# High parts of two weight matrices: rounded on the way in by DMA engines instead of by ScalarE

### Which function is being tuned?

```python
def _L0_ffn_ref(x, c1_w, c2_w, w1, w2t):          # DIM 512, INTER 1792, blocks of 32
    xf = x.reshape(B * T, M)
    inter = xf @ c1_w.T @ c2_w.T
    blk = inter.reshape(B * T, n_blocks, SPARSITY)
    idx = jnp.argmax(blk, axis=-1) + jnp.arange(0, INTER, SPARSITY)
    h = jax.nn.relu(jnp.einsum('bkm,bm->bk', w1[idx], xf))
    return jnp.einsum('bk,bkm->bm', h, w2t[idx]).reshape(B, T, M)

x = x + jnp.tanh(g_xattn[0]) * _L0_xattn_ref(_layernorm(x), ctx_1024, Wq, Wk, Wv, Wskip)
x = x + jnp.tanh(g_ffn[0]) * _L0_ffn_ref(_layernorm(x), c1_w, c2_w, w1, w2t)
```

### Which lines change?

ScalarE no longer writes the high parts of w2 (14 chunks) and of w1's chunks 4 to 13 (10 chunks). GpSimd instead issues twelve transfers of two chunks each, from float32 in HBM to the float32r tiles, which the DMA engines round on the way. The raw chunks are loaded as before, since the low parts are still raw minus high. The waits of the low parts go to the semaphores of both transfers.

```diff
+    DMA_FROM = 4
+        s_w1_hi = {n: sem(f"w1_{n}_hi_in") for n in range(DMA_FROM // 2, STEPS)}
+        s_w2_hi = [sem(f"w2_{n}_hi_in") for n in range(STEPS)]
 # GpSimd
             def w1_low(k):
-                if k in POOL_BOTH:
+                if k >= DMA_FROM:
+                    pool.wait_ge(s_w1[k // 2], 16)
+                    pool.wait_ge(s_w1_hi[k // 2], 16)
+                elif k in POOL_BOTH:
...
+            def load_w1_hi(n):
+                nc.gpsimd.dma_start(w1T_hi[:, 2 * n:2 * n + 2, :], w1T[:, 2 * n:2 * n + 2, :]).then_inc(s_w1_hi[n], 16)
+
+            def load_w2_hi(n):
+                nc.gpsimd.dma_start(w2_hi[:, 2 * n:2 * n + 2, :], w2[:, 2 * n:2 * n + 2, :]).then_inc(s_w2_hi[n], 16)
+
             def w2_low(k):
-                pool.wait_ge(w2_hi_ready, k + 1)
+                pool.wait_ge(s_w2[k // 2], 16)
+                pool.wait_ge(s_w2_hi[k // 2], 16)
...
             x_rstd_step(1)
+            load_w1_hi(2)
+            load_w1_hi(3)
             up_low(1)
+            load_w1_hi(4)
             w1_low(0)
             w1_low(1)
+            load_w1_hi(5)
+            load_w1_hi(6)
             w1_high(2)
             normalise(0, 0)
             normalise(0, 1)
             normalise(1, 0)
             c2_low(0)
             normalise(1, 1)
+            load_w2_hi(0)
+            load_w2_hi(1)
             c1_low()
             mean1(2)
             ctx_low(2)
             w1_high(3)
             rstd2_step(0)
             w2_low(0)
+            load_w2_hi(2)
             rstd2_step(1)
             rstd1_step(2)
             w1_low(2)
...
             w2_low(1)
+            load_w2_hi(3)
...
             w2_low(2)
+            load_w2_hi(4)
             rstd2_step(2)
             w2_low(3)
+            load_w2_hi(5)
             rstd1_step(3)
             w2_low(4)
+            load_w2_hi(6)
 # ScalarE
-            def w2_high(k):
-                act.wait_ge(s_w2[k // 2], 16)
-                nc.scalar.activation(w2_hi[:, k, :], w2_raw[:, k, :], ACT.Copy).then_inc(w2_hi_ready, 1)
             exps(1, 1)
             PT_high(0, 1)
             PT_high(1, 0)
-            w1_high(4)
             c2_high(1)
             mean(2)
             ctx_high(2)
             PT_high(1, 1)
             centre(2)
-            w1_high(5)
-            w2_high(0)
-            w2_high(1)
-            w2_high(2)
             xfT_high(0)
-            w1_high(6)
-            w1_high(7)
-            w1_high(8)
             xfT_high(1)
...
 # (the other w1_high(9..13) and w2_high(3..13) go in the same way)
 # VectorE
             def w1_low(k):
-                dve.wait_ge(w1_hi_ready, act_chunks(k))
+                dve.wait_ge(s_w1[k // 2], 16)
+                dve.wait_ge(s_w1_hi[k // 2], 16)
```

More of the change, by code:

```diff
@@ L248, in flamingo_gated_layer @@
         w1_pool_lo_ready = sem("w1_pool_lo_ready")
-        w2_hi_ready = sem("w2_hi_ready")
         w2_lo_ready = sem("w2_lo_ready")
@@ L800, in _ @@
             relu(0, 0)
-            w2_high(3)
             c2_high(2)
             ctx_high(3)
-            w1_high(9)
             relu(0, 1)
-            w1_high(10)
-            w2_high(4)
             PT_high(2, 0)
@@ L813, in _ @@
             hT_high(0, 1)
-            w1_high(11)
-            w2_high(5)
             mean(3)
-            w1_high(12)
-            w2_high(6)
             centre(3)
             relu(0, 3)
-            w1_high(13)
             AV_high(3)
@@ L824, in _ @@
             hT_high(0, 2)
-            w2_high(7)
             mean(4)
@@ L836, in _ @@
             t_high(2)
-            w2_high(8)
             hT_high(0, 4)
             PT_high(3, 1)
-            w2_high(9)
-            w2_high(10)
             hT_high(0, 5)
-            w2_high(11)
-            w2_high(12)
             centre(4)
@@ L849, in _ @@
             norm1(4)
-            w2_high(13)
             up_high(4)
```

### What did one profiled run look like?

How to read it: one execution, slowest core, us unless ns; L and a number is a source line. 1 busy time by engine, 2 the same in 40 slices (tenths; PEclk the granted TensorE clock), 3 DMA queues, 4 the chain that set the end, 5 groups by cost and what they waited for, 6 DMA issues and landing times.

```text
span 232.8 us, 4025 instructions
## 1 busy us (share of the span) xinstructions
PE 224.0 (96%) x1452; PEld 196.3 (84%) x1452; DVE 168.4 (72%) x298; ACT 117.7 (51%) x336; POOL 116.6 (50%) x137
## 2 busy tenths in 40 slices
PE   7698999999999999999999999999999999999995
PEld 2566599999877899989988899988998899999994
DVE  3757899999599686989548576989658465972612
ACT  3799849966685644664742416644631312131130
POOL 6698789899899641754331601742341402230240
PEclk9999999999999999999999999999999999999999
DMA  6999932210200013111011023111011013121002
GB/s 189 396 408 410 402 122 45 25 23 0 48 1 11 14 23 113 25 24 23 0 25 23 0 25 113 24 25 24 0 23 25 0 23 115 23 46 25 11 11 90
DMA packets 20931, 17.19 MB, mean 74 GB/s; under 512 B 16176, under 2 KB 16816, under 8 KB 20912
## 3 DMA queue, kind: packets, MB, share of 16 engines
q1 hardware_dynamic: 20480, 16.69, 23.0%
q10 hardware_dynamic: 432, 0.26, 0.5%
HBM read 11.17 MB, written 2.10 MB: 57 GB/s over the span
## 4 chain that ended last, share of the span: by engine, by line
PE 84%; DVE 5%; ACT 5%; DMA 3%; issue 2%; POOL 1%; SPq 1%; DVEq 0%
PE HT L340 11%; PE ffn L340 11%; PE HT L341 11%; PE HT L342 11%; PE ffn L342 10%; PE ffn L341 10%; PE in L1331 3%; PE att L340 3%; DMA w_raw<-in_w1T 3%; ACT probs L679 3%; PE att L342 2%; PE att L341 2%; PE att L1278 2%; PE att L1295 2%; PE in L1315 1%
## 5 line engine op out<-in xcount | busy, mean ns | idle before, releaser
L500 POOL TENSOR_TENSOR hT_lo<-h,hT_hi 128x512 fp32r<-128x512 f32 x28 | 36.1, 1293 | 52.5 <-ACT hT_hi L711 52.5
L340 PE MATMUL HT<-xfT,w1T_hi 128*128 128x256 f32 x208 | 58.8, 283 | 0.0
L341 PE MATMUL HT<-xfT,w1T_hi 128*128 128x256 f32 x208 | 58.1, 279 | 0.0
L342 PE MATMUL HT<-xfT,w1T_lo 128*128 128x256 f32 x208 | 58.1, 279 | 0.0
L340 PE MATMUL ffn<-w_hi,hT_hi 128*128 128x512 f32 (+1 forms) x112 | 43.1, 384 | 0.0
L342 PE MATMUL ffn<-w_hi,hT_lo 128*128 128x512 f32 (+1 forms) x112 | 42.4, 379 | 0.0
L341 PE MATMUL ffn<-w_lo,hT_hi 128*128 128x512 f32 (+1 forms) x112 | 42.3, 378 | 0.0
L340 PEld LDWEIGHTS HT<-xfT,w1T_hi 128*128 128x128 f32 x208 | 39.0, 188 | 0.7 <-DVE h L1046 0.3
L341 PEld LDWEIGHTS HT<-xfT,w1T_hi 128*128 128x128 f32 x208 | 39.0, 188 | 0.5
L342 PEld LDWEIGHTS HT<-xfT,w1T_lo 128*128 128x128 f32 x208 | 39.0, 188 | 0.0
L1031 DVE TENSOR_TENSOR_SCAN first<-doubling,in 128x512 bf16<-128x512 bf16 (+1 forms) x32 | 34.7, 1086 | 1.0
(11 more groups left out here) (188 smaller groups left out, 438.4 us busy)
## 6 DMA issues: line engine op xcount, KB each, us to landing
w_raw<-in_w1T SPq DMA_DIRECT2D x7, 512.0 KB, 8.1
w_raw<-in_w SPq DMA_DIRECT2D x7, 512.0 KB, 15.2
out<-rows SPq DMA_DIRECT2D x7, 256.0 KB, 2.3
rows<-in_x SPq DMA_DIRECT2D x1, 1024.0 KB, 18.4
c_raw<-in_c2T SPq DMA_DIRECT2D x1, 640.0 KB, 9.0
rows<-in_x SPq DMA_DIRECT2D x2, 256.0 KB, 3.9
rows<-in_x SPq DMA_DIRECT2D x1, 512.0 KB, 10.0
firstT<-first SPq DMA_TRANSPOSE x32, 2.4
```

The lines of the kernel that those rows point to most:

```text
L340: nc.tensor.matmul(ps, lhs_hi, rhs_hi, start=start, stop=False)
L341: nc.tensor.matmul(ps, lhs_hi, rhs_lo, start=False, stop=False)
L342: return nc.tensor.matmul(ps, lhs_lo, rhs_hi, start=False, stop=stop)
L500: nc.gpsimd.tensor_tensor(hT_lo[:, m % 2, :], h[:, m % 2, :], hT_hi[:, m % 2, :].bitcast(f32), ALU.subtract).then_inc(hT_lo_ready, 1)
```

### What were the times without the change?

| | before |
|---|---|
| time, median of 3 | 235.6 us (234.82 to 237.66) |
| profiled execution, its own time | 234.61 us |
| its span in the trace | 232.8 us |
| TensorE busy | 224.0 us (96%) |
| VectorE busy | 168.4 us (72%) |
| ScalarE busy | 117.7 us (51%) |
| GpSimd busy | 116.6 us (50%) |
| read from HBM / written | 11.17 MB / 2.10 MB |

### What was expected?

TensorE was taken to set the end, and full DMA engines the start: 235.6 + 5.8 us for the late rstd = 241.4 us, a little more for slower rounding transfers or clock: 241.8 us; range 236.5 to 249 us.

### Faster or slower?

Slower: a run takes 4.1% more time than it did.

| | before | after |
|---|---|---|
| time, median of 3 | 235.6 us | 244.88 us (244.82 to 244.89) |
| ratio | | 1.041 (95% interval 1.0377 to 1.0444) |
| span of the profiled execution | 232.8 us | 243.0 us |
| TensorE busy | 224.0 us | 227.5 us |
| ScalarE busy | 117.7 us | 105.7 us |

The account below looks back on a forecast made before the run.

Parts of the forecast that it names:

- TensorE sets the end and ScalarE's freed time is worth nothing: From 30 us on TensorE hardly idles, so ScalarE's 24 dropped copies, about 15 us, buy almost nothing.
- The raw pair lands late by the added bytes over 405 GB/s: 9 us, so GpSimd goes on at 30.5 us: Before GpSimd's first low part of w2: 3.7 MB added, w2's first raw pair landing at about 30.5 instead of 21 to 22 us.
- Rounding transfers: Transfers rounded by the DMA engines might move below 405 GB/s, adding a little to 241.4 us, within the 241.8 us forecast.
- rstd 5.8 us late, and HT with it: Tile 1's rstd, behind GpSimd's first low part of w2, moves from 26.03 to about 31.8 us, delaying the first HT matmul.
- A longer wait may lower TensorE's clock: Longer waits might lower TensorE's clock, full throughout before; counted only in the little more from 241.4 to 241.8 us.
- The issues delay the softmax by 2 to 3 us, hidden under the wait: Issues at an estimated microsecond each on GpSimd delay the softmax before its low part of w2, hidden under the same wait.
- Later TensorE gives back at most 1 us: After the start TensorE has little idle time to give anything back, at most about 1 us.

### Why was the prediction right, and which of its terms were short?

**The main cause: 3.7 MB of rounding transfers in the stretch in which the DMA engines were already full, with a wait that they lengthen in GpSimd's fixed order ahead of a step on the critical chain.** The change issues seven of its twelve transfers before GpSimd's first low part of w2. That step needs w2's first raw pair and high pair. It ran at 31.40 us instead of 24.26 us, with GpSimd idle for 6.77 us, and behind it the rstd of tile 1 (a small step of the layer norm, which the first w1 product, HT, needs) at 33.24 us instead of 26.03 us. That is 7.2 us of the 10.2 us by which the span of the profiled execution grew.

Three runs with 3.7 MB of such transfers each, seven in number, show that it is their place that costs. With w2's part of the change alone, its first two transfers issued at about 20 us, the kernel lost 3.25%. With those two issued at about 8 us it lost 1.6%. With seven transfers that were all issued after 31 us, for w1's last four chunks and w2's last ten, it lost 1.1%. The five w1 transfers alone, all early, cost 2.9%.

Moving that one wait behind the rstd, with every transfer kept, brought the rstd to 27.42 us and the first HT matmul to 31.5 us, but the time to 240.30 and 242.25 us in two executions and 244.59 and 244.82 us in two others. In the traced one, of 244.82 us, VectorE then waited 6.2 us for the transposed masks. So the wait held the chain, but taking it away does not by itself bring all of the time back.

Point by point:

- *TensorE sets the end and ScalarE's freed time is worth nothing.* Right: ScalarE's busy time fell from 117.7 to 105.7 us, and the kernel became slower by 9.3 us by the medians.
- *The raw pair lands late by the added bytes over 405 GB/s: 9 us, so GpSimd goes on at 30.5 us.* Right to 0.9 us: the DMA engines moved 404 to 409 GB/s from 10 to 40 us, and it went on at 31.40 us. With the w1 transfers alone (2.62 MB) the pair was there at 28.7 us, with two early w2 transfers alone (1.05 MB) at 24.5 us, where the same sum, its start taken from the landing at 31.3 us in the changed kernel, gives 28.8 and 24.9 us. Rounding transfers did not move below that rate.
- *What that sum left out is the high pair.* In the changed kernel the raw pair came last. But a transfer of 0.52 MB issued from GpSimd into the full stretch landed after 7.5 to 10.7 us there, in a quiet one after 3.8 to 3.9 us. With the w2 part alone, GpSimd waited for the high pair, issued at 20 us, until 28.1 us; with that pair issued at about 8 us, GpSimd went on at 24.5 us and the kernel took 238.67 us instead of 242.38 us. The page "DMA: Bandwidth & Descriptors" of the Trainium skill, section "Issuing engines are not separate DMA queues", says that transfers started by any engine run on the same 16 DMA engines and interleave. The trace agrees: over 8 to 32 us GpSimd's and SyncE's queue together moved 408 GB/s, no more than SyncE's alone had (410 and 405 GB/s).
- *rstd 5.8 us late, and HT with it.* Short: 7.2 and 8.4 us. GpSimd went on 0.9 us later than summed, and the issue of the next transfer, 0.6 us, stands between the low part and rstd and was not counted.
- *A longer wait may lower TensorE's clock.* Named, but priced with other things at 0.4 us. The granted clock was 0.50 from 34.0 us on, after some 5.5 us without work, and full again at 40.9 us. From xf's transpose to the first HT matmul TensorE took 4.2 us instead of 3.05 us, and ten HT matmuls took 0.21 us instead of 0.12 us: 2.1 us in all. With the idle stretch filled by matmuls the clock stayed full and TensorE was 2.3 us ahead at the end of its next idle stretch, 0.45 us of which it had gained before; then the clock fell behind that one, and the time was 245.39 us. So about 1.9 to 2.1 us are shown for their place, not as a saving. The clock was also 0.50 from 10.0 to 13.3 us, which the prediction did not name; by the next point it added nothing to the delay that was there already.
- *The issues delay the softmax by 2 to 3 us, hidden under the wait.* Hidden, yes, but each issue took about 0.6 us and not one microsecond, and the input of rstd was 1.3 us late. With both the wait and some loads moved, and the clock at 1.00 from 10 to 27 us, it was as late (rstd at 27.40 us, behind its input), so there the issues alone account for it. With no transfer before 31 us but the clock at 0.51 from 11.4 to 14.6 us, rstd was at 26.90 us, so an early fall of the clock alone cost nearly as much. In the changed kernel both are there and do not add up.
- *Later TensorE gives back at most 1 us.* It lost more first. Without ScalarE's w2 parts to wait for, GpSimd runs on unbroken beside VectorE's low part of w1's chunk 12, which took 3.86 us instead of 2.04 us; TensorE idled 2.28 us instead of 0.47 us. Moving one GpSimd step made it 2.61 us and the idle time 1.0 us. What TensorE gained elsewhere is at most the 0.9 us that the sum below leaves over.

The terms of the span: 7.2 (rstd) + 1.1 + 1.0 (clock) + 1.8 (the subtraction) - 0.9 = 10.2 us. The last term is what is left over and is not shown as one thing; of it, 0.4 us is a wait of TensorE before the product with the attention's probabilities that is there before and not after.

So the mechanism was right and three terms were short: rstd's delay (5.8 us for 7.2 us, of which 0.6 us is the issue between), the clock (0.4 us, with other things, for 2.1 us), and VectorE's longer subtraction (nothing for 1.8 us). The forecast of 241.8 us was 3.1 us short of the measured time, and the range, 12.5 us wide, held it.

What the prediction did not see is that a second wait stood close behind the first. SyncE's queue, whose loads now end late, also carries the masks' transposes. With GpSimd's wait moved away, VectorE waited 6.2 us for them; with 3.1 MB of loads moved from before the first two to behind them, the next two were late and the kernel took 247.67 us. In the change itself this is hidden, since everything had already shifted: a mask landed after 4.0 us at most. That the masks' wait is what kept the time up when GpSimd's wait was moved is read from that trace; the run that was to remove it only made the next masks later, so this is not shown by an experiment. Not tried: giving the transposes a queue of their own.

### What carries over to other kernels?

Before moving work to the DMA engines, look at the share of the stretch in which the transfers will be issued: in a full stretch every added byte moves each later landing by its time at the full rate, and a transfer of 0.52 MB issued into it landed 7.5 to 10.7 us after its issue here, not 4. Then follow each queue and each engine's fixed order for what stands behind the first wait, since removing one such wait here exposed the next. An engine with a low busy share (ScalarE, 51%) is not worth relieving while it causes no idle time of TensorE.

### What did the runs show of the hardware?

- A float32 subtraction of 128x512 on VectorE with both inputs in SBUF took 0.68 us at its shortest, and 2.04, 2.61 or 3.86 us beside GpSimd steps; in the last two it ended 0.56 us after GpSimd's next pause (at 76.35 us in the changed kernel, at 73.22 us with one step moved). The page "SBUF — State Buffer" of the Trainium skill, section "Who interferes with whom", says that such an instruction contends with a GpSimd instruction that reads SBUF. The trace agrees, but at 73.05 us in the changed kernel the wait spans the end of one GpSimd instruction and four more in a row.
- A mask transpose that lands in 2.4 us with quiet DMA engines took up to 9.1 us while the loads were ending, and 11.9 us behind 3.1 MB in its own queue.
- TensorE's clock fell within its idle stretch of 5.9 us, to 0.50 at 34.0 us, 0.45 us before the work went on. It also fell behind a stretch of 2.3 us in one kernel (0.73) and not in another (1.00 from 76 to 90 us in the changed kernel). Behind 1.4 us without work it was 0.50 from 10.0 to 13.3 us in the changed kernel, and behind 1.97 us without work, at the same place, 1.00 in the kernel before. What decides this is open.
